# Weights of a strided convolution loaded by two DMA queues instead of one

**Profiler page.** The page is one execution under the profiler, slowest core; times in us unless marked ns, Lnnn a source line. Parts: engine busy times, 40 slices in busy tenths (PEclk is TensorE's granted clock), DMA queues, the critical chain, the costliest instruction groups (busy, mean ns, idle before and its releaser), DMA issues.

```text
span 49.9 us, 1826 instructions; the slowest of 8 cores (49.1 to 49.9 us)
## 1 busy us (share of the span) xinstructions
PE 37.4 (75%) x809; PEld 28.3 (57%) x809; DVE 17.1 (34%) x52; ACT 22.6 (45%) x43; POOL 12.4 (25%) x27
## 2 busy tenths in 40 slices
PE   3993791998994799995899579669969990989000
PEld 4991090281392293560899469569868980967000
DVE  0001730000000000000000077979999899991300
ACT  0900970140540051814100599977664838495300
POOL 5994000000000000000000000484769745730000
PEclk9999999999999999999999999999999999999975
DMA  0399798999998999999960000000000063368580
GB/s 0 42 277 256 206 297 250 308 298 285 293 339 291 337 336 320 305 347 358 326 241 21 0 0 13 0 0 13 0 0 13 0 285 135 148 269 328 218 302 8
DMA packets 4760, 9.32 MB, mean 187 GB/s; under 512 B 529, under 2 KB 1170, under 8 KB 4754
## 3 DMA queue, kind: packets, MB, share of 16 engines
q1 hardware_dynamic: 4608, 9.09, 56.2%
q10 hardware_dynamic: 146, 0.13, 0.8%
HBM read 7.12 MB, written 2.10 MB: 185 GB/s over the span
## 4 chain that ended last, share of the span: by engine, by line
DMA 25%; SPq 19%; PE 15%; ACT 14%; DVE 12%; issue 3%; POOL 3%
DMA wp_sb<-wp_in 25%; SPq L199 11%; PE ps_b L235 8%; SPq L192 7%; ACT v_heads L380 4%; PE ps_a L317 3%; DVE sums L500 3%; ACT exps L389 3%; DVE attn_t L510 3%; ACT L370 3%; ACT out_sb L405 2%; DVE shifted L495 2%; DVE recips L505 2%; PE ps_a L334 2%; PE ps_b L334 2%
## 5 line engine op out<-in xcount | busy, mean ns | idle before, releaser
L235 PEld LDWEIGHTS ps_b<-x_sb,wp_sb 128*64 128x64 f32 x224 | 8.7, 136 | 4.2 <-DMA wp_sb<-wp_in 3.7
L361 ACT ACTIVATE q_sb<-ps_a,head_sb 128x512 f32<-128x512 f32 x8 | 5.5, 685 | 11.5 <-PE ps_a L226 11.5
L235 PE MATMUL ps_b<-x_sb,wp_sb 128*64 128x81 f32 x224 | 9.6, 237 | 0.8 <-DMA wp_sb<-wp_in 0.8
L226 PE MATMUL ps_a<-x_sb,head_sb 128*64 128x512 f32 x28 | 7.4, 617 | 2.3 <-DMA x_sb<-x_in 2.3
L558 POOL TENSOR_TENSOR shifted<-copied,maxes 128x288 f32<-128x288 f32 x3 | 2.1, 687 | 27.7 <-DVE maxes L490 27.7
L470 DVE TENSOR_TENSOR k_heads<-ps_a,head_sb 128x144 f32<-128x144 f32 (+2 forms) x3 | 1.0, 377 | 22.3 <-PE ps_a L261 22.3
L570 POOL TENSOR_TENSOR attn<-exps,recips 128x144 f32<-128x144 f32 x15 | 6.7, 466 | 3.8 <-DVE recips L505 3.7
L277 PE MATMUL ps_b<-k_heads,q_sb 128*32 128x72 f32 x256 | 5.5, 242 | 0.3 <-DVE k_heads L470 0.3
L277 PEld LDWEIGHTS ps_b<-k_heads,q_sb 128*32 128x32 f32 x256 | 5.0, 112 | 0.6 <-DVE k_heads L470 0.5
L389 ACT ACTIVATE exps<-shifted 128x288 f32<-128x288 f32 x8 | 3.6, 444 | 2.4 <-DVE shifted L495 1.9
L510 DVE STREAM_TRANSPOSE attn_t<-attn 128x384 f32<-128x384 f32 x8 | 4.3, 538 | 0.0
(11 more groups left out here) (47 smaller groups left out, 35.6 us busy)
## 6 DMA issues: line engine op xcount, KB each, us to landing
wp_sb<-wp_in SPq DMA_DIRECT2D x15, 256.0 KB, 10.6
x_sb<-x_in SPq DMA_DIRECT2D x7, 324.0 KB, 10.4
out<-out_sb SPq DMA_DIRECT2D x2, 512.0 KB, 3.1
out<-out_sb SPq DMA_DIRECT2D x3, 256.0 KB, 2.6
head_sb<-head_in SPq DMA_DIRECT2D x1, 399.5 KB, 3.9
wp_sb<-wp_in SPq DMA_DIRECT2D x2, 128.0 KB, 11.3
mats_sb<-mats_in SPq DMA_DIRECT2D x1, 192.0 KB, 10.8
out<-out_sb ACTq DMA_DIRECT2D x1, 128.0 KB, 2.1
```

The costliest lines, as they stand in the source:

```text
L226: mm = nc.tensor.matmul(ps_a[half:half + COLS, kh % Q_BANKS, :], wq[:, half:half + COLS], own, start=True, stop=True)
L235: mm = nc.tensor.matmul(ps_b[half:half + COLS, CONV_BANK, 0:CELLS], wp_sb[:, kh, kw, half:half + COLS], pixels(kh)[:, kw, :], start=(kh + ...
L361: nc.scalar.activation(q_sb[:, :, :, kh * WS:(kh + 1) * WS].rearrange("p i j w -> p (i j) w"), ps_a[:, kh % Q_BANKS, :].rearrange("p (w n) ...
```

**Old kernel.**

| | us |
|---|---|
| median of 3 runs | 52.87 |
| lowest and highest | 52.52, 53.27 |
| the profiled execution | 52.02 |
| span of its slowest core (core 6) | 49.9 |
| spans of all cores | 49.1 to 49.9 |
| TensorE (PE) busy | 37.4 |
| ScalarE (ACT) busy | 22.6 |
| VectorE (DVE) busy | 17.1 |
| last matmul of the convolution ends | 27.95 |

**Reference program.**

```python
pf = lax.conv_general_dilated(x, Wp, (WS, WS), 'VALID', dimension_numbers=('NCHW', 'OIHW', 'NCHW'))
pf = pf + bp[None, :, None, None]
inv = gamma * lax.rsqrt(var + EPS)
pf = (pf - mean[None, :, None, None]) * inv[None, :, None, None] + beta[None, :, None, None]
pf = jax.nn.gelu(pf, approximate=False)
q = _conv1x1(x, Wq, bq)
...
kv = _conv1x1(pf, Wkv, bkv).reshape(BN, 2 * dh, hh, ww)
k, v = (kv[:, :dh], kv[:, dh:])
...
attn = jnp.einsum('bpqd,bpdk->bpqk', q, ku) * scale
attn = jax.nn.softmax(attn, axis=-1)
out = jnp.einsum('bpqk,bpdk->bpqd', attn, vu)
...
return _conv1x1(out, Wo, bo)
```

**Modification.** ScalarE's queue issues the second halves (for row 7 the second and third pieces) of the weights of rows 1 to 7. Those of rows 1 to 3 are issued at the start, behind the small load of rows_in; those of row 4 + kh follow ScalarE's copy of the queries of row kh. SyncE's queue issues all other loads in the order of before. Sizes, places in memory, semaphores and the work of TensorE stay.

```diff
+AHEAD = 3
...
+        def load_weights(queue, kh, n):
+            a, b = W_PARTS[kh][n]
+            at = (kh * WS + a) * C * C
+            piece = wp[at:at + (b - a) * C * C].rearrange("(c n) -> c n", c=C)
+            queue.dma_start(wp_sb[:, kh, a:b, :].rearrange("p w o -> p (w o)"), piece).then_inc(w_landed[kh][n], 16)
...
                     kh = int(what[1])
-                    for n, (a, b) in enumerate(W_PARTS[kh]):
-                        at = (kh * WS + a) * C * C
-                        piece = wp[at:at + (b - a) * C * C].rearrange("(c n) -> c n", c=C)
-                        sp.dma_start(wp_sb[:, kh, a:b, :].rearrange("p w o -> p (w o)"), piece)\
-                            .then_inc(w_landed[kh][n], 16)
+                    for n in range(len(W_PARTS[kh]) if kh == 0 else 1):
+                        load_weights(sp, kh, n)
...
         @block.scalar
         def _(act):
+            def second_weights(kh):
+                for n in range(1, len(W_PARTS[kh])):
+                    load_weights(act, kh, n)
+
             act.dma_start(rows_sb[:, :, :], rows).then_inc(rows_landed, 16)
+            for kh in range(1, AHEAD + 1):
+                second_weights(kh)
             act.wait_ge(var_eps_ready, 1)
...
                     ACT.Identity, bias=vec(BQ)).then_inc(q_kept, 1)
+                if AHEAD + 1 + kh < WS:
+                    second_weights(AHEAD + 1 + kh)
```

**Estimate beforehand.** The kernel was taken to wait for its loads, with only the last stretch TensorE's own; 24.2 + 0.75 + 4.01 = 28.96 against 27.95 us gave 1.0 us, taken as 0.7, so 53.6 us, range 52.2 to 54.9.

**Effect.** Run time went up by 1.9%.

| | before | changed |
|---|---|---|
| median, us (4 runs each) | 52.7 | 53.85 |
| lowest and highest, us | 52.19, 53.27 | 53.03, 54.28 |
| ratio to before | | 1.0186, interval 1.0113 to 1.0259 |
| span of the slowest core, us | 49.9 (core 6) | 51.2 (core 0) |
| GELU starts, over the 8 cores, us | 27.46 to 27.98 | 28.37 to 29.45 |

The account below looks back on a forecast made before the run.

Parts of the forecast that it names:

- the order in which the bytes of the late rows land: End of the load stage: second halves of rows 5 to 7 move ahead of row 7's pixels, ending the convolution 1.0 us later.
- The weights landed early: Load stage: on their own queue all second halves land ahead of the pixels of row 7, 0.77 MB more in front.
- the 2.2 us forecast: Pixels of row 7: 0.77 MB more ahead of them at 327 to 354 GB/s delays their landing by 2.2 us.
- Which wait would be the last: TensorE: pixels of row 7 land near 24.2 us, then the first half of row 5's weights takes 0.75 us.
- The sum: End of the convolution: 24.2 + 0.75 + 4.01 = 28.96 us against 27.95 before, 1.0 us later.
- The tail of 4.01 us: Rows 5 to 7 of the convolution: 96 matmuls in one go, taken as TensorE's own work, 4.01 us.
- an uneven share of the queues: Load stage: where two queues share unevenly, some of the 1.0 us delay may not come; 0.7 us taken.
- The early slip: Start of the convolution: head and row 0 share the engines with 0.77 MB of later weights; 4.72 us slips 1 to 2.
- The rival of more bandwidth: Loads over 24 us: two queues give 8% more bandwidth, ending 1.8 us earlier, near 51.9 us; faster by over 2%: 0.12.

Follow-up runs that it names:

- the second run of the changed kernel: The unaltered changed kernel measured again in a later session beside the kernel before: 54.27 against 53.36 us, ratio 1.023 (1.009 to 1.037).

**Why the prediction was right, and where its steps missed.**

The kernel took 53.85 us against 52.7 (ratio 1.019, interval 1.011 to 1.026); 53.6 us had been forecast, in a range of 52.2 to 54.9.

**The main cause is the order in which the bytes of the late rows land, as forecast.** Second halves of weights, which TensorE needs late, land ahead of pixels and first halves that it needs sooner, and more work is left behind its last wait. The last weights land no later than before (26.3 to 26.9 us over the eight cores, 26.7 to 27.3 before), but GELU starts 2.07 to 2.74 us behind them and no longer 0.66 to 0.75. The pixels of row 7 land at 23.5 to 24.7 us (22.0 to 22.6 before) and the first weights of row 5 at 24.6 to 25.7 (22.7 to 23.9 before), with 96 matmuls of 3.42 us still to come.

Four changed kernels bear this out. With the second halves of rows 4 to 7 on ScalarE's queue alone, the kernel took 55.03 us against 53.55 (ratio 1.032), though the first rows and their clock were undisturbed. With those of rows 1 to 3 alone it took 53.29 against 53.55 (0.994). One queue that issues all loads, with every second half ahead of the pixels of row 6, took 54.87 against 53.55 (1.031). With the second halves of rows 4 to 7 issued only when the queries of the row before had been copied, the pixels of row 7 landed at 21.7 to 22.4 us, as early as before the change.

In the changed kernel the pixels of row 6 reach TensorE on its slowest core at 22.86 us where it had taken them at 19.48 on the same core, 3.4 us later; over the eight cores they land 0.8 to 3.4 us later. Before, none of the second halves of rows 4 to 7 stood ahead of these pixels. Now, on that core, those of rows 4 to 6 have landed, 0.79 MB, which at the 306 to 330 GB/s of the windows from 14 to 22 us is 2.4 to 2.6 us; those of row 7 were under way and landed at 23.8 and 25.0 us. On the other seven cores two second halves had landed ahead of them. The first weights of row 4 follow, at 23.79 for 20.15.

**The weights landed early, as forecast, though not all of them so early.** It had been said that on a queue of their own the second halves would land ahead of the pixels of row 7. Over the eight cores this held in part: on five those of rows 4 to 6 did, on three only those of rows 4 and 5, and the last piece of row 7 came 0.2 to 2.6 us behind the pixels. So these pixels came 1.1 to 2.5 us later than before on the same cores, against the 2.2 us forecast. The change moves no bytes away and does not raise the rate: 295 GB/s from 2 to 24 us on the slowest core, 296 before. The second halves landed 7.7 us (median) after their issue on ScalarE's queue, the pieces on SyncE's 11.4 us (pixels) and 13.4 us (weights). That TensorE has the second half of a row early is of no use while it waits for that row's first half.

**Which wait would be the last: right on six cores, missed on the slowest.** The forecast had the pixels of row 7 land near 24.2 us and then, as the last wait, the first weights of row 5 at 24.95. The pixels landed at 23.5 to 24.7 us. On six of the eight cores TensorE's last wait was for these weights and ended at 24.70 to 25.71 us; in the second run of the changed kernel the slowest core's was too, until 26.97. On the slowest core of the first run TensorE took the pixels of row 7 at 24.91 without a wait; it had been held one step earlier, by the pixels of row 6. From their landing at 22.82 us its own work makes up the rest: 1.09 for their queries, 1.20 for the taps of row 4, 0.87 for the queries of row 7 and 3.42 for the last three rows of taps end at 29.4.

**The sum: near, by two terms that offset each other.** The end of the convolution was forecast at 28.96 us, as 24.2 + 0.75 + 4.01, and measured at 29.43. The start of the last three rows of taps, forecast at 24.95, was 26.01 by the chain of waits, 1.06 late. The tail of 4.01 us was too long: it was read as TensorE's own work, but in the kernel before the last three rows went at the pace of their landings. There, on the slowest core, their seven pieces landed one after another from 23.9 to 27.3 us, and on every core GELU started 0.66 to 0.75 us behind the last of them. With the change, where TensorE waited for none of them, the 96 matmuls took 3.42 us. The difference of 0.59 took back more than half of the first miss; that is luck. The forecast then cut the delay from 1.0 to 0.7 us for an uneven share of the queues; nothing measured called for that cut, and the median lost 1.15 us.

**The early slip: wrong in place, right in size.** The first queries were said to start 1 to 2 us later than 4.72 us. They did not: the first pixels, whose load is issued first, were in time for 4.46 us (4.45 before, on the same core). What slipped were the weights behind it: on the same core, the second half of row 0 from 7.54 to 8.69 us and the first of row 1 from 10.14 to 11.70.

**The fall of the clock was not foreseen.** On the slowest core TensorE waited 2.10 and 1.20 us for the two halves of row 0 and 1.20 us for the pixels of row 1 (before, on that core, 1.12, 1.14 and 1.17), and its mean granted clock from 10 to 14 us was then 0.60, a mixture of full speed and the lower level of 1.2 GHz; before it was 1.00. Its busy time from 6 to 10 us was 2.01 us, and 2.02 before, so busy time alone does not explain the fall. It did not make the loss: with small matmuls in the waits of the changed kernel the clock was 1.00 from 10 us on, on all eight cores, and the kernel took 55.07 against 53.55 us. It is not free on every core, though. With the second halves of rows 1 to 3 moved alone, the slowest core ran the taps of a row in 2.43 us at the low clock for 1.28 at the full one, and waited for no load afterwards; still the kernel was no slower (0.994).

**The rival of more bandwidth fell.** Near 51.9 us had been put down for two queues that keep the engines 8% fuller. Over the windows from 2 to 24 us, weighted by length, the slowest core moved 295 GB/s with the change and 296 before. The Trainium skill says, on the page DMA: Bandwidth & Descriptors, section "Issuing engines are not separate DMA queues", that transfers started by different engines run on the same 16 DMA engines and interleave, so that a second issuer saves issue time only; the trace agrees on the rate, with these 295 and 296 GB/s.

What stays open: whether a split over two queues can beat one. Holding the second halves of rows 4 to 7 back until the row before had its queries copied gave 54.83 against 53.36 us, since on the slowest core that of row 4, issued at 18.59 us, was used only at 26.00; no gate between these two was tried.

**What to carry to other kernels.**

Here, where the transfers already filled the DMA engines, a second queue added no rate (295 and 296 GB/s); it took rate from the first and so changed the order of landing. Write down the order in which the consumer needs the pieces, and add up for each the bytes that stand ahead of it on all queues together: here 0.79 MB that landed ahead of the pixels of row 6 on the slowest core, and more under way beside them, delayed them by 3.4 us there, and the kernel became 1.2 us slower. Look also at how much work is left when the last piece has landed: 0.7 us before, 2.1 to 2.7 with the change. A gate on the issue has to open earlier than the need by the landing time under load, which was 7.5 to 8.6 us here for the second halves of rows 4 to 7 on the changed kernel's slowest core.

**What the runs showed of the hardware beyond what was expected.**

- Two queues do not keep one order: 256 KB pieces landed 7.7 us after issue on the short queue and 13.4 us on the long one (medians of the slowest core), at an unchanged total rate of 295 GB/s (296 before).
- In the changed kernel the granted clock from 10 to 14 us was 0.50 to 0.65 on seven of eight cores, behind waits such as the 2.10 and 1.20 us of core 0; no core of the kernel before left 1.00 there. With small matmuls in these waits it was 1.00 on all eight. On core 0 TensorE was busy for 2.0 us of the 4 just before, in the changed kernel and in the kernel before alike.
- A chain of waits can show a stretch of matmuls as one piece of TensorE's work although it goes at the pace of its loads: 96 matmuls took 4.01 us while their weights landed one piece after another, and 3.42 us where they waited for none.
